# A graph attention layer with residual and normalisation on one core: the mask's columns divided anew between POOL and TensorE, the normalised results made by ScalarE

## The diff under test

`PE_MASKED` goes from 512 to 256: from the fourth tile on TensorE adds the mask in 256 columns and POOL in 768. In `edges` the mask product comes ahead of the last products where TensorE masks only a part. The normalised rows are made by ACT, one activation per tile with a scale and a bias per row; DVE makes the bias for four tiles at a time (`shifts`), a loop step after the variances and ahead of that step's merge. POOL keeps the inverse standard deviation, one loop step earlier than it was. The last tile's row is normalised by DVE, as it was.

```diff
-PE_MASKED = 512
+PE_MASKED = 256
...
             if g >= 2:
                 pe.wait_ge(scores_ready, g - 1)
-            for kind, moving in ((2, (0, 1)), (3, (0,))):
-                for m in moving:
-                    for c in range(0, N, BANK):
-                        pe.matmul(z[:, c:c + BANK], hT[:, b % 2, kind, t * P:(t + 1) * P],
-                                  hT[:, b % 2, m, c:c + BANK],
-                                  start=(kind == 2 and m == 0), stop=(kind == 3 and c >= masked_on_pe(g)))
-            pe.wait_ge(mask_ready, g + 1)
-            for c in range(0, masked_on_pe(g), BANK):
-                last = pe.matmul(z[:, c:c + BANK], ident_bf[:, :], mask[:, g % MASK_SLOTS, c:c + BANK],
-                                 start=False, stop=True)
+            rows = slice(t * P, (t + 1) * P)
+            covered = masked_on_pe(g)
+            def product(kind, m, start, stop):
+                for c in range(0, N, BANK):
+                    last = pe.matmul(z[:, c:c + BANK], hT[:, b % 2, kind, rows], hT[:, b % 2, m, c:c + BANK],
+                                     start=start, stop=stop)
+                return last
+            def mask_part(stop):
+                pe.wait_ge(mask_ready, g + 1)
+                for c in range(0, covered, BANK):
+                    end = min(c + BANK, covered)
+                    last = pe.matmul(z[:, c:end], ident_bf[:, :], mask[:, g % MASK_SLOTS, c:end], start=False, stop=stop)
+                return last
+            product(2, 0, True, False)
+            product(2, 1, False, False)
+            if covered == N:
+                product(3, 0, False, False)
+                last = mask_part(True)
+            else:
+                mask_part(False)
+                last = product(3, 0, False, True)
             last.then_inc(edges_ready, 1)
...
+        def shifts(dve, n, g, count):
+            rows = slice(g % Y_SLOTS, g % Y_SLOTS + count)
+            dve.wait_ge(std_ready, n + 1)
+            dve.scalar_tensor_tensor(shift[:, rows], mean_var[:, rows, 0], -1.0, std_inv[:, rows],
+                                     op0=ALU.mult, op1=ALU.mult).then_inc(shift_ready, 1)
...
-            eng.wait_ge(std_ready, n + 1)
+            act.wait_ge(shift_ready, n + 1)
...
-            for s in range(g, g + count):
-                r = s % Y_SLOTS
-                last = eng.tensor_scalar(y_out[:, k, s % Q, :], y[:, r, 0:D], mean_var[:, r, 0:1], std_inv[:, r:r + 1],
-                                         ALU.subtract, ALU.mult)
+            r = g % Y_SLOTS
+            return act.activation(y_out[:, k, g % Q, :], y[:, r, 0:D], ACT.Identity, bias=shift[:, r:r + 1],
+                                  scale=std_inv[:, r:r + 1])
...
         # POOL's loop
-                if g % Q == 2 and g >= Q:
-                    inverse_std(pool, g // Q - 1, g - Q - 2, Q)
-                if g >= Q + 2:
-                    done = normalise(pool, (g - 2) // Q - 1, g - Q - 2, 1)
-                    if g % Q == 1:
-                        done.then_inc(out_ready, 1)
-            normalise(pool, QUADS - 2, G - Q - 2, 1)
-            normalise(pool, QUADS - 2, G - Q - 1, 1).then_inc(out_ready, 1)
+                if g % Q == 1 and g >= Q:
+                    inverse_std(pool, g // Q - 1, g - Q - 1, Q)
             inverse_std(pool, QUADS - 1, G - Q, 3)
-            normalise(pool, QUADS - 1, G - Q, 3).then_inc(out_ready, 1)
             inverse_std(pool, QUADS, G - 1, 1)
...
         # ACT's loop
                 if g + 2 < G:
                     exponentials(act, g + 2)
+                if g >= Q + 2:
+                    done = normalise(act, (g - 2) // Q - 1, g - Q - 2)
+                    if g % Q == 1:
+                        done.then_inc(out_ready, 1)
...
         # DVE's loop
                 if g % Q == 1 and g >= Q:
                     variances(dve, g // Q - 1, g - Q - 1, Q)
+                if g % Q == 2 and g >= Q:
+                    shifts(dve, g // Q - 1, g - Q - 2, Q)
                 if g + 2 < G:
                     merge(dve, g + 2)
...
             variances(dve, QUADS - 1, G - Q, 3)
+            shifts(dve, QUADS - 1, G - Q, 3)
```

More of the change, by code:

```diff
@@ L130, in gnn_layer @@
         std_inv = sb("std_inv", [P, Y_SLOTS])
+        shift = sb("shift", [P, Y_SLOTS])
         variance = sb("variance", [P, G])
@@ L174, in gnn_layer @@
         std_ready = sem("std_ready")
+        shift_ready = sem("shift_ready")
         last_out_ready = sem("last_out_ready")
@@ L544, in inverse_std, with normalise, normalise_last @@
             pool.tensor_tensor(std_inv[:, rows], variance[:, g:g + count], power[:, 0:count], ALU.pow).then_inc(std_ready, 1)
-        def normalise(eng, n, g, count):
+        def shifts(dve, n, g, count):
[3 more added lines that the diff above has]
+                                     op0=ALU.mult, op1=ALU.mult).then_inc(shift_ready, 1)
+        def normalise(act, n, g):
             k = g // Q % 2
-            eng.wait_ge(std_ready, n + 1)
+            act.wait_ge(shift_ready, n + 1)
             if g >= 2 * Q:
-                eng.wait_ge(out_stored[k], 16 * (g // (2 * Q)))
-            for s in range(g, g + count):
-                r = s % Y_SLOTS
-                last = eng.tensor_scalar(y_out[:, k, s % Q, :], y[:, r, 0:D], mean_var[:, r, 0:1], std_inv[:, r:r + 1],
-                                         ALU.subtract, ALU.mult)
-            return last
+                act.wait_ge(out_stored[k], 16 * (g // (2 * Q)))
+            r = g % Y_SLOTS
+            return act.activation(y_out[:, k, g % Q, :], y[:, r, 0:D], ACT.Identity, bias=shift[:, r:r + 1],
+                                  scale=std_inv[:, r:r + 1])
+        def normalise_last(dve, n, g):
+            k = g // Q % 2
+            dve.wait_ge(std_ready, n + 1)
+            dve.wait_ge(out_stored[k], 16 * (g // (2 * Q)))
+            r = g % Y_SLOTS
+            dve.tensor_scalar(y_out[:, k, g % Q, :], y[:, r, 0:D], mean_var[:, r, 0:1], std_inv[:, r:r + 1],
+                              ALU.subtract, ALU.mult).then_inc(last_out_ready, 1)
         def needs_general(eng):
@@ L696, in _ @@
                     exponentials(act, g + 2)
+                if g >= Q + 2:
+                    done = normalise(act, (g - 2) // Q - 1, g - Q - 2)
+                    if g % Q == 1:
+                        done.then_inc(out_ready, 1)
+            normalise(act, QUADS - 2, G - Q - 2)
+            normalise(act, QUADS - 2, G - Q - 1).then_inc(out_ready, 1)
+            normalise(act, QUADS - 1, G - Q)
+            normalise(act, QUADS - 1, G - Q + 1)
+            normalise(act, QUADS - 1, G - Q + 2).then_inc(out_ready, 1)
             with act.If(needs_general(act)):
@@ L738, in _ @@
             variances(dve, QUADS, G - 1, 1)
-            normalise(dve, QUADS, G - 1, 1).then_inc(last_out_ready, 1)
+            normalise_last(dve, QUADS, G - 1)
             dve.tensor_scalar(faults[:, 2 * G:3 * G], variance[:, :], VAR_LIMIT, -1.0, ALU.is_lt, ALU.mult).then_inc(faults_step, 1)
```

## The program it belongs to

```python
e_0 = leaky_relu(einsum('bid,bjd->bij', h * a_0[:, 0], h), 0.2)
scores = where(adj == 1, e_0, -9e15)
alpha = softmax(scores, axis=-1)
y = x + einsum('bij,bjd->bid', alpha, h)          # h is x
out = (y - mean(y)) / sqrt(var(y) + 1e-5)         # over the last axis
```

## Baseline

| | |
|---|---|
| time, median of 3 runs | 275.57 us (274.98 to 276.27) |
| profiled execution, its own time | 275.46 us |
| its span | 273.6 us |
| granted TensorE clock, mean | 0.994 |
| busy, share of the span: PE | 257.2 us, 94% |
| DVE | 224.5 us, 82% |
| ACT | 217.9 us, 80% |
| POOL | 227.3 us, 83% |
| weight loads (PEld) | 196.2 us, 72% |

### One profiled run, no edit

The page is one execution under the profiler, slowest core; times in us unless marked ns, Lnnn a source line. Parts: engine busy times, 40 slices in busy tenths (PEclk is TensorE's granted clock), DMA queues, the critical chain, the costliest instruction groups (busy, mean ns, idle before and its releaser), DMA issues.

```text
span 273.6 us, 6878 instructions
## 1 busy us (share of the span) xinstructions
PE 257.2 (94%) x2580; PEld 196.2 (72%) x2580; DVE 224.5 (82%) x460; ACT 217.9 (80%) x233; POOL 227.3 (83%) x241
## 2 busy tenths in 40 slices
PE   7699999999999999999999999999999999999861
PEld 3267777777777867876787777778777867887650
DVE  1468798979979898888979798898988899788863
ACT  4598987889788987979878897879879797877640
POOL 3667587898997899888997989988998789988755
PEclk9999999999999999999999999999999999999997
DMA  5997343546285534926465452845355444101021
GB/s 146 382 364 283 133 153 120 197 122 211 89 258 166 174 98 132 284 87 193 156 193 181 138 184 81 258 166 186 97 169 168 124 153 151 38 2 41 0 80 38
DMA packets 26769, 42.39 MB, mean 155 GB/s; under 512 B 2160, under 2 KB 18544, under 8 KB 26736
## 3 DMA queue, kind: packets, MB, share of 16 engines
q1 hardware_dynamic: 26736, 41.95, 47.9%
HBM read 37.75 MB, written 4.19 MB: 153 GB/s over the span
## 4 chain that ended last, share of the span: by engine, by line
POOL 64%; issue 30%; DMA 3%; POOLq 1%; SPq 1%; DVE 0%; PE 0%
POOL mask L398 24%; POOL y_out L555 13%; POOL sloped L410 13%; POOL std_inv L544 6%; POOL x_pair L386 6%; DMA adj_in<-in_adj 3%; POOL xs L371 2%; POOLq L397 0%; SPq L569 0%; POOLq L409 0%; POOLq L48 0%; SPq L311 0%; POOLq L552 0%; SPq L566 0%; DVE fault_count L742 0%
## 5 line engine op out<-in xcount | busy, mean ns | idle before, releaser
L485 DVE SCALAR_TENSOR_TENSOR pT_lo<-ps_trans,pT_hi 128x1024 f16<-128x1024 f32 x64 | 78.2, 1222 | 34.3 <-ACT pT_hi L479 34.3
L410 POOL TENSOR_TENSOR sloped<-sloped,mask 128x512 f32<-128x512 f32 x61 | 70.7, 1159 | 31.2 <-ACT sloped L436 31.2
L424 PE MATMUL ps_edge<-hT 128*128 128x512 f16 x384 | 93.2, 378 | 2.7 <-DVE hT L362 1.3
L436 ACT ACTIVATE sloped<-ps_edge 128x1024 f32<-128x1024 f32 x64 | 65.7, 1027 | 35.2 <-PE ps_edge L429 34.3
L499 PE MATMUL ps_out<-x_pair,pT_hi 128*128 128x129 f16 x512 | 90.5, 219 | 1.4 <-DVE y L513 1.4
L502 PE MATMUL ps_out<-x_pair,pT_lo 128*128 128x129 f16 x512 | 90.6, 221 | 0.0
L501 PE MATMUL ps_out<-x_pair,pT_hi 128*128 128x128 f16 x512 | 90.4, 218 | 0.0
L448 DVE CUSTOM_DVE_ANT_0 neg_scores<-ps_edge,sloped 128x1024 f32<-128x1024 f32 x64 | 77.4, 1210 | 3.6 <-ACT sloped L436 3.6
L458 ACT ACTIVATE probs<-neg_scores,row_min 128x1024 f32<-128x1024 f32 x64 | 73.8, 1153 | 2.2 <-DVE row_min L448 1.5
L470 PEld LDWEIGHTS ps_trans<-ident,probs 128*128 128x128 f32 x512 | 58.1, 140 | 20.6 <-ACT probs L458 11.3
L470 PE MATMUL ps_trans<-ident,probs 128*128 128x128 f32 x512 | 66.9, 274 | 4.7 <-DVE pT_lo L485 4.7
(11 more groups left out here) (47 smaller groups left out, 146.0 us busy)
## 6 DMA issues: line engine op xcount, KB each, us to landing
adj_in<-in_adj SPq DMA_DIRECT2D x64, 512.0 KB, 4.0
out<-y_out SPq DMA_DIRECT2D x15, 256.0 KB, 2.5
x_raw<-in_x SPq DMA_DIRECT2D x7, 512.0 KB, 6.0
x_raw<-in_x SPq DMA_DIRECT2D x2, 256.0 KB, 3.1
out<-y_out SPq DMA_DIRECT2D x1, 192.0 KB, 2.1
a_cols<-in_a SPq DMA_DIRECT2D x4, 0.5 KB, 4.5
out<-y_out SPq DMA_DIRECT2D x1, 64.0 KB, 1.6
a<-in_a SPq DMA_DIRECT2D x1, 0.5 KB, 2.0
```

The source lines that it names most:

```text
L410: pool.tensor_tensor(sloped[:, g % 2, c:N], sloped[:, g % 2, c:N], mask[:, g % MASK_SLOTS, c:N], ALU.add).then_inc(masked_ready, 1)
L424: pe.matmul(z[:, c:c + BANK], hT[:, b % 2, kind, t * P:(t + 1) * P], hT[:, b % 2, m, c:c + BANK], start=(kind == 2 and m == 0), stop=(kind ...
L436: act.activation(sloped[:, g % 2, :], ps_edge[:, g % 2, :], ACT.Relu, scale=(1.0 - SLOPE) / SLOPE).then_inc(sloped_ready, 1)
L485: dve.scalar_tensor_tensor(pT_lo[:, g % 2, :], ps_trans[:, :, :].rearrange("p t d -> p (t d)"), P_SCALE, pT_hi[:, g % 2, :], op0=ALU.mult, ...
```

## On the chip

New time over old: 1.0998, so slower.

The changed kernel takes 302.09 us (301.81 to 304.3), against 275.27 us before in the same measurements: the ratio is 1.0998, with a 95% interval of 1.0966 to 1.1029 (the two medians alone give 1.097). It is slower by 26.8 us. The span of its profile is 300.1 us, 26.5 us longer than before.

What follows compares the result with a forecast made beforehand. TensorE bounds the kernel at 3.96 us a tile. Per eight tiles, 1.8 us of waits against 0.86 saved and 0.4 vanishing lose 0.5, some 3.5 us over the run; the end gains 0.7: 278.2 us, range 272 to 283.

Steps and rivals of the forecast that it cites:

- TensorE sets the pace: Steady stretch: the matmul engine bounds the kernel, 48 tiles in 190 us, 3.96 us a tile.
- a wait of DVE for POOL's root passes through the merge to the edge products: VectorE's shift before its merge needs POOL's inverse root (1035 ns); the late merge frees TensorE's PSUM buffer late.
- the root near 123.5, and the merge ... from about 123.6: Trace times in us after the change: POOL's root ends near 123.5; VectorE's merge, at 121.25 before, runs about 123.6 to 124.8.
- the forecast of 1.2 and 0.6 us of idle TensorE: TensorE waits about 1.2 us where POOL scales x, about 0.6 us four tiles later; 1.8 us per eight tiles.
- 0.4 us of old waits: Per eight tiles, about 0.4 us of earlier waits vanish inside the new ones, offsetting part of the 1.8 us.
- forecast was 0.5: Net loss of 0.5 us per eight tiles, some 3.5 us over the run.
- 6.5 us from the halved mask product: TensorE sheds half of one 512-column mask product per tile, about 0.107 us each, 6.5 us over 61 tiles.
- 0.7 us at the end: The kernel's end gains about 0.7 us, as POOL's last normalisations leave the way.
- the prediction had estimated 300: ScalarE gains 64 small activations at 0.3 us each; its 23.8 us of idle time ahead of the slope holds most.

## Afterwards

### Why the prediction was wrong

The main cause of the 26.8 us is the new bias step on DVE, ahead of the merge that frees TensorE's PSUM buffer. Put one loop step later, with nothing else moved but the activations that use it, the kernel takes 271.11 us instead of 302.09. The step costs in two ways, which a run with a short memset behind POOL's root tells apart. With it the bias still waits for the root but no longer runs beside POOL's addition, and the kernel takes 281.93 us, in one run. So about 20 us (302.09 less 281.93) are the hold-up by POOL's addition, the clock that falls behind it included, and about 11 us (281.93 less 271.11) are the wait for the root. The 20 us are what the hold-up costs on top of that wait: with the step one loop step later, where DVE does not wait, it was still held for up to 0.93 us, and TensorE waited for the merge 0.7 us in the whole run.

Point by point:

- That TensorE sets the pace, and that a wait of DVE for POOL's root passes through the merge to the edge products, was forecast and is what happened. The direction was right.
- The step that failed is "the root near 123.5, and the merge ... from about 123.6": it gave the bias step about 0.1 us. It took 1.60 us at that place in a batch, and 1329 ns in the mean of sixteen. For want of these 1.5 us the forecast of 1.2 and 0.6 us of idle TensorE became 2.0 us in the mean of the 14 waits recorded (28.0 us over 14). The trace of the kernel before would have warned. Its variances, also 128x4 from two SBUF tiles, take 144 ns at best and 1178 at most, and each of the six long ones (over 1.1 us) ran beside the same POOL instruction of 1.13 us, in which it makes the low float16 part of `x` (`x_pair`), and ended with it:

```profile
L538 DVE TENSOR_TENSOR variance<-mean_var,eps_part x17: 144/163/1178, 38.5 to 268.4; 128x4 f32<-128x4 f32 x15, 128x3 f32<-128x3 f32 x1, 128x1 f32<-128x1 f32 x1
...
164.12 1.05 POOL L398 TENSOR_SCALAR mask<-adj_in 128x1024 bf16<-128x1024 int32 x1
165.12 1.14 POOL L386 TENSOR_TENSOR x_pair<-xs,x_pair 128x512 f16<-128x512 f32 x1
...
165.10 1.18 DVE L538 TENSOR_TENSOR variance<-mean_var,eps_part 128x4 f32<-128x4 f32 x1
```

- The wait itself was sized well only in sum. Forecast were 1.2 and 0.6 us in turn, 1.8 us per eight tiles, less 0.4 us of old waits that would vanish inside the new ones: over seven to eight batches 10 to 11 us, against the 10.8 us between the two runs. But in the run with the memset TensorE waited about 0.9 and 0.65 us in turn, 1.5 us, and the old waits did not vanish there: the transposes waited for the split 6.6 us, where it was 4.7 us before. That the totals meet is in part luck. Even without the hold-up a batch of eight tiles took 32.7 us there, 1.0 us more than the 31.7 before; forecast was 0.5.
- Why it is held is in part argued. The bias reads two tiles in SBUF. It took 0.16 us beside a POOL memset, which only writes; 1.6 us beside POOL's addition of 1.65 us, which reads two SBUF tiles; and, one loop step later, up to 0.93 us beside POOL's mask, which reads one. Each time it was held it ended with POOL's instruction. DVE's merge, with one input in PSUM, keeps its time (1210 ns in the mean before, 1212 after), though many of the merges run beside a part of the addition. The Trainium skill, page "SBUF — State Buffer", section "Who interferes with whom", says that a VectorE instruction with two SBUF inputs contends with a GpSimd instruction that reads SBUF, not with one that only writes it. That section of the Trainium skill calls the lock on the shared ports exclusive, and says that the order of issue decides which engine is blocked. The traces here agree: POOL was first by 0.06 us where the bias took 1.60 us, and the writing memset did not hold the bias. The order is hard to read where the starts lie closer: the variance above began 0.02 us ahead of the instruction that held it, while POOL's mask still ran. No run here tells the ports from another cause that the two engines share.
- The granted clock was left out of the sum. Three of the holes of some 2 us were followed by about 3.4 us each at the lower level, and TensorE worked about 5 us longer for it. The price in time was less: two batches of eight tiles in which the clock fell took 36.30 and 36.31 us, those beside them with full clock 35.46 us. In the run with the memset, where the holes were shorter (10.6 us in 14), the clock did not fall in the loop.
- The gain was a little too large. Forecast were 6.5 us from the halved mask product and 0.7 us at the end. With the bias out of the way, made by POOL (271.07 us) or by DVE one loop step later (271.11 us), the kernel gains 4.4 us. The product did give 6.5 us (24.9 us before, 18.4 us with the step later). From the start of the last split to the end it took 9.4 us before and 8.4 us with the step later, so the end gave 1.0 us. The transposes' wait for the split went from 4.7 to 7.8 us, which takes 3.1 of the 6.5 us back; 6.5 less 3.1 plus 1.0 is the 4.4 us.

The accounts of TensorE's time nearly meet. The edge products' wait grew by 27.3 us (28.0 less 0.7), the lower clock made its work about 5 us longer, the transposes' wait grew by 0.8 us, the mask product gave 6.5 us: 26.6 us of the 26.8 us. With the end, 1.0 us shorter, it is 25.6 us, so that about 1 us stays without a place.

### What to carry to other kernels

A tiny instruction costs what it waits for and what it collides with, so when a small step moves to another engine, look where its input is made and what both engines do at that moment. If the other engine goes on to its next large operation at the same event, the small one can meet it nearly every time (here in 13 of 15); put the step one round later, or on the engine that makes its input. Price a new instruction by the longest time of its likes in the trace, not only by the shortest, and when a mean lies far above the minimum, look at what the other engines did beside the long ones.

### What the runs showed of the hardware

A DVE instruction of 128x4 elements with two SBUF inputs lasted 1.60 us beside a POOL addition of 1.63 us that had begun 0.06 us ahead of it, and 0.16 us beside a POOL memset: a memset of 0.32 us, put in fifteen times between the two, made the kernel 20 us faster. Beside a POOL instruction with one SBUF input it was held too, up to 0.93 us. An activation of 128x128 with a scale and a bias per row takes 489 ns; the prediction had estimated 300.
